# The front of a two-expert router reordered, and an operand split moved from VectorE to ScalarE

### Which function is being tuned?

```python
def _L0_ffn_ref(x, sw1, swg, sw2, rw1, rwg, rw2, Wg, Wdown, Wup, biases):
    ...
    shared = x2 @ sw1.T * _sqrelu(x2 @ swg.T) @ sw2.T
    xl = x2 @ Wdown.T
    ...
    for e in range(E):
        ye = xl @ rw1[e].T * _sqrelu(xl @ rwg[e].T) @ rw2[e].T
        acc = acc + w_dense[:, e:e + 1] * ye
    return (shared + acc @ Wup.T).reshape(b, s, d)

def _L1_ffn_ref(x, Wsh_up, Wsh_down, Wrt_up, Wrt_down, W_router):
    ...
    sh_mid = gelu(einsum('th,ehd->ted', xt, Wsh_up))
    shared_out = einsum('ted,edh->th', sh_mid, Wsh_down)
    probs = softmax(xt @ W_router)
    top_v, top_i = top_k(probs, K_TOP)
    gate = sum(one_hot(top_i, E_rt) * top_v[..., None], axis=1)
    rt_mid = gelu(einsum('th,ehd->ted', xt, Wrt_up))
    routed_out = einsum('ted,edh->th', rt_mid * gate[:, :, None], Wrt_down)
    return (shared_out + routed_out).reshape(B, S, H)

x = x + _L0_xattn_ref(8, 256, 512, L0_xattn_time_decay, L0_xattn_time_first, _layernorm(x), ctx_2048)
x = x + _L0_ffn_ref(_layernorm(x), ...)
x = x + _L1_xattn_ref(_layernorm(x), ctx_2048, ctx_2048, ...)
x = x + _L1_ffn_ref(_layernorm(x), ...)
```

### What does the change do?

In the latent stage the copy that makes the high part of the expert's weights moves from VectorE to ScalarE; the subtraction for the low part stays on VectorE, one step later. In the router's stage the raw weights of router and shared expert are loaded during the output stage before it and are all copied first by ScalarE; all statistics come first; the normalized rows have two buffers and the turned rows four banks; the members are marked group by group; the planning steps for the first and second choice are joined; TensorE's products of the shared expert for group 2 and for two tiles of group 1 go from ahead of the slots to behind them. The diff is cut to its core: dropped lines are declarations, memory places and renamed semaphores.

```diff
+            def high_weights(e, i):
+                act.wait_ge(w_loaded[i], (e - i) * 8 + 16)
+                act.activation(wp[i][0][:, :], raw[:, i], ACT.Copy).then_inc(w_hi, 1)
+            latent_hi(0)
+            high_weights(0, 0)
+            for g in range(1, NG):
+                latent_hi(g)
             def hi(n, m):
                 act.wait_ge(hid_ready, n + 1)
                 wait_count(act, down_done, n - 3)
...
                     act.activation(relu2[:, m % 2], relu[:, m % 2], ACT.Square).then_inc(relu2_ready, 1)
+                    if m % HALVES == DOWN_LAG and not (last and m > HALVES):
+                        i = m // HALVES
+                        wait_count(act, down_done, (e + i) * HALVES)
+                        high_weights(e + i + 1, (i + 1) % 2)
             pair_of_experts(0)
-            with act.Fori(1, E0 // 2) as pair:
+            with act.Fori(1, E0 // 2 - 1) as pair:
                 e = 2 * pair
                 pair_of_experts(e)
+            pair_of_experts(E0 - 2, last=True)
             for m in range(2 * HALVES - SPLIT_LAG, 2 * HALVES):
                 hi((E0 - 2) * HALVES + m, m)
...
-            def split_weights(e, i):
-                dve.wait_ge(w_loaded[i], (e - i) * 8 + 16)
-                dve.tensor_copy(wp[i][0][:, :], raw[:, i]).then_inc(w_hi, 1)
+            def low_weights(e, i):
                 dve.wait_ge(w_hi, e + 1)
                 dve.tensor_tensor(wp[i][1][:, :], raw[:, i], whole(wp[i][0][:, :]), ALU.subtract).then_inc(w_lo, 1)
...
+                    if m % HALVES == DOWN_LAG + 1 and not (last and m > HALVES):
                         i = m // HALVES
-                        wait_count(dve, down_done, (e + i) * HALVES)
-                        split_weights(e + i + 1, (i + 1) % 2)
+                        low_weights(e + i + 1, (i + 1) % 2)
             latent_lo(0)
-            split_weights(0, 0)
+            low_weights(0, 0)
             for g in range(1, NG):
                 latent_lo(g)
...
+def load_shared(eng, kept, io):
+    first, rest = kept.shared_loaded
+    eng.dma_start(kept.shared_raw[:, 0, 0:KD * E1].rearrange("p (k e) -> p k e", k=KD),
+                  io["w_router"].rearrange("(k p) e -> p k e", p=P)).then_inc(first, 16)
+    for k in range(KD):
+        eng.dma_start(kept.shared_raw[:, 1 + k, :], io["wsh_up"][k * P:(k + 1) * P, :]).then_inc(rest, 16)
+    for j in range(2 * HID // P):
+        eng.dma_start(kept.shared_raw[:, 1 + KD + j, :], io["wsh_down"][j * P:(j + 1) * P, :]).then_inc(rest, 16)
...
         @block.sync
         def _(sp):
             split.load(sp)
+            load_shared(sp, kept, io)
...
+            xn = early.sb("xn3", [P, 2, GT, D])
...
+        norm_bank = turn_bank + row_bank
...
-            split.load(sp)
...
+            def norm_factors(g):
+                part = slice(g * GT, (g + 1) * GT)
+                pool.wait_ge(meanvar_ready, g * GT + GT)
+                pool.tensor_scalar(vareps[:, part], meanvar[:, part, 1], LN_EPS, None, ALU.add).then_inc(vareps_ready, 1)
+                pool.tensor_scalar(minus_mean[:, part], meanvar[:, part, 0], -1.0, None, ALU.mult).then_inc(vareps_ready, 1)
+                pool.wait_ge(vareps_ready, 2 * g + 2)
+                pool.tensor_tensor(rstd[:, part], vareps[:, part], minus_half[:, part], ALU.pow).then_inc(rstd_ready, 1)
+                pool.wait_ge(rstd_ready, g + 1)
+                pool.tensor_tensor(offset[:, part], minus_mean[:, part], rstd[:, part], ALU.mult).then_inc(offset_ready, 1)
+            pool.memset(minus_half[:, :], -0.5).then_inc(half_set, 1)
+            for part in w_route:
+                pool.memset(part[:, :, E1:P].bitcast(F32), 0.0).then_inc(pad_set, 1)
+            pool.wait_ge(half_set, 1)
+            norm_factors(0)
+            split.on_pool(pool, range(1))
...
-            norm.on_pool(pool, 3)
+            norm_factors(1)
+            split.on_pool(pool, range(1, 3))
+            norm_factors(2)
+            split.on_pool(pool, range(3, 1 + KD))
+            norm_factors(3)
             split.on_pool(pool, range(1 + KD, len(split.parts)))
...
         def _(act):
             def normed_x(g):
-                for i in range(GT):
-                    wait_count(act, turned, (g - 1) * GT + i + 1)
-                    wait_count(act, row_stored[i], 16 * g)
-                    norm.rows_on_scalar(act, g, i, kept.x[:, g * GT + i, :], xn[:, i, :])
+                act.wait_ge(offset_ready, g + 1)
+                for i in range(GT):
+                    n = g * GT + i
+                    if g >= 2:
+                        act.wait_ge(turned, n - 2 * GT + 1)
+                        act.wait_ge(row_stored[g % 2][i], 16)
+                    act.activation(xn[:, g % 2, i, :], kept.x[:, n, :], ACT.Identity, scale=rstd[:, n:n + 1],
+                                   bias=offset[:, n:n + 1]).then_inc(normed, 1)
...
-            split.on_scalar(act, range(1))
+            split.on_scalar(act, range(len(split.parts)))
             normed_x(0)
-            split.on_scalar(act, range(1, 3))
+            normed_x(1)
             high_x(0)
-            normed_x(1)
-            split.on_scalar(act, range(3, 1 + KD))
+            normed_x(2)
             high_x(1)
+            normed_x(3)
             logits_copy(0)
-            normed_x(2)
+            high_x(2)
             turned_logits(0)
+            logits_copy(1)
+            high_x(3)
+            turned_logits(1)
+            logits_copy(2)
+            turned_logits(2)
             gelu(0, 0)
-            high_x(2)
-            logits_copy(1)
-            normed_x(3)
-            turned_logits(1)
-            gelu(0, 1)
-            high_x(3)
-            logits_copy(2)
-            split.on_scalar(act, range(1 + KD, len(split.parts)))
-            turned_logits(2)
-            gelu(0, 2)
             logits_copy(3)
             turned_logits(3)
-            gelu(0, 3)
-            for g in (1, 2):
-                for j in range(NH):
-                    gelu(g, j)
+            for j in range(1, NH):
+                gelu(0, j)
+            for j in range(NH):
+                gelu(1, j)
             act.wait_ge(shifted, 2)
             act.activation(flat(probs[:, :, :]), flat(logits[:, :, :]), ACT.Exp).then_inc(exped, 1)
...
-            for j in range(NH):
-                gelu(LAST, j)
+            for g in range(BEFORE, NG):
+                for j in range(NH):
+                    gelu(g, j)
...
-                norm.meanvar_alone_on_vector(dve, g)
+                for n in range(g * GT, (g + 1) * GT):
+                    dve.bn_stats(stats[:, n, :], kept.x[:, n, :]).then_inc(stats_ready, 1)
+                for n in range(g * GT, (g + 1) * GT):
+                    dve.wait_ge(stats_ready, n + 1)
+                    dve.bn_aggr(meanvar[:, n, :], stats[:, n, :]).then_inc(meanvar_ready, 1)
...
-            def members(found):
+            def members(g, found):
+                part = slice(g * GT, (g + 1) * GT)
                 dve.wait_ge(plan, found)
-                on(dve.tensor_copy(choice[:, :, :], index8[:, :, 0:2].rearrange("p j c -> p c j")))
-                dve.wait_ge(set_pool, 2)
-                for c in range(2):
-                    last = step.tick(dve.tensor_tensor(picked[:, c], along(expert_no[:, :], NT, 1),
-                                                       along(choice[:, c], E1, 2), ALU.is_equal))
-                dve.wait_ge(plan, last)
-                dve.tensor_tensor(member[:, :, :], picked[:, 0], picked[:, 1], ALU.add).then_inc(member_ready, 1)
+                on(dve.tensor_copy(choice[:, :, part], index8[:, part, 0:2].rearrange("p j c -> p c j")))
+                on(dve.tensor_tensor(picked[:, :, part], along(along(expert_no[:, :], GT, 1), 2, 1),
+                                     along(choice[:, :, part], E1, 3), ALU.is_equal))
+                dve.tensor_tensor(member[:, part], picked[:, 0, part], picked[:, 1, part], ALU.add).then_inc(member_ready, 1)
...
-            def plan_slots():
+            def plan_tiles():
                 on(dve.tensor_tensor(wide[:, 0:E1, :], along(counts[:, :, NT - 1], NT, 2), along(tile_ends[:, 0:NT], E1, 1),
                                      ALU.is_gt))
                 on(dve.tensor_reduce(tiles[:, :], wide[:, 0:E1, :], AX_X, ALU.add))
                 on(dve.tensor_tensor_scan(slot_end[:, :], all_ones[:, 0:E1], tiles[:, :], 0.0, ALU.mult, ALU.add))
-                step.tick(dve.tensor_scalar(slot_limit[:, :], slot_end[:, :], float(SLOTS), None, ALU.min))
                 on(dve.tensor_tensor(slot_start[:, :], slot_end[:, :], tiles[:, :], ALU.subtract))
...
+            def place():
+                part = wide[:, 0:2 * NT, :].rearrange("p (c j) e -> p c j e", c=2)
+                on(dve.tensor_tensor(part, picked[:, :, :, :], along(base[:, :, :], 2, 1), ALU.mult))
+                on(dve.tensor_reduce(rank[:, :, :], part, AX_X, ALU.add))
```

(211 more changed lines are left out.)

76 lines of the change are left out of this document (10 added, 66 removed).

### Where does the old version spend its time?

One profiled execution on the slowest core, in us unless ns is written; L12 is line 12 of the kernel. 1 busy time (PEld: TensorE's weight loads), 2 busy tenths in 40 slices (PEclk: granted clock), 3 DMA queues, 4 the chain that ended last, 5 costly groups with the idle time before them and its releaser, 6 DMA issues. The chain is left out here.

```text
span 1148.4 us, 14655 instructions
## 1 busy us (share of the span) xinstructions
PE 938.2 (82%) x4164; PEld 727.3 (63%) x4165; DVE 707.3 (62%) x1208; ACT 490.2 (43%) x886; POOL 385.9 (34%) x330
## 2 busy tenths in 40 slices
PE   1257767989999999984987896895798899999993
PEld 1145655767777777762776674683676666667672
DVE  5988997567777777765541785864574233233246
ACT  3435424267777777762334453434621211111110
POOL 4422100057777777773000001104201222122165
PEclk9978879989999999996999898897999899999997
DMA  6210000031221212203001101004122475774368
GB/s 221 65 37 24 13 1 1 9 141 58 101 80 70 100 70 81 100 0 101 1 1 32 69 37 38 1 1 148 74 74 92 136 228 194 237 228 130 109 198 259
DMA packets 37255, 102.16 MB, mean 89 GB/s; under 512 B 5136, under 2 KB 6160, under 8 KB 34640
## 3 DMA queue, kind: packets, MB, share of 16 engines
q1 hardware_dynamic: 22832, 66.76, 16.6%
q0 software_dynamic: 6320, 20.71, 6.3%
q10 hardware_dynamic: 8064, 14.21, 3.4%
HBM read 80.82 MB, written 20.84 MB: 89 GB/s over the span
## 5 line engine op out<-in xcount | busy, mean ns | idle before, releaser
L764 POOL TENSOR_TENSOR expert_hid<-expert_prod,expert_gates 128x512 f32<-128x512 f32 x128 | 212.4, 1665 | 72.3 <-DVE expert_prod L831 71.2
L831 DVE TENSOR_TENSOR expert_prod<-up,expert_relu 128x512 f32<-128x512 f32 x128 | 88.3, 690 | 70.4 <-ACT expert_relu L793 70.4
L1965 DVE COPY slot_y<-row 128x512 f32<-128x512 f32 x47 | 32.5, 692 | 137.4 <-PE row L2154 137.4
L1719 POOL DMA_INDIRECT slot_rows<-xn_scratch,slot_token x47 | 45.0, 958 | 199.9 <-PE turn L2128 147.5
L788 ACT ACTIVATE expert_relu<-gate 128x512 f32<-128x512 f32 x128 | 76.7, 599 | 67.9 <-PE gate L61 67.9
L822 DVE TENSOR_TENSOR expert_hidp_lo<-expert_hid,expert_hidp_hi 128x512 fp32r<-128x512 f32 x128 | 96.0, 751 | 0.1
L2144 PE MATMUL up<-w_ring,slot_xt 128*128 x376 | 93.1, 391 | 3.2 <-DVE slot_xt L1958 2.4
L2154 PE MATMUL row<-w_ring,slot_mid_t 128*128 x188 | 88.4, 593 | 0.6 <-ACT slot_mid_t L1778 0.6
L781 ACT ACTIVATE expert_hidp_hi<-expert_hid 128x512 fp32r<-128x512 f32 x128 | 80.0, 625 | 4.0 <-POOL expert_hid L764 1.9
L793 ACT ACTIVATE expert_relu<-expert_relu 128x512 f32<-128x512 f32 x128 | 79.5, 621 | 0.1
L2144 PEld LDWEIGHTS up<-w_ring,slot_xt 128*128 128x128 f32 x376 | 69.0, 194 | 15.0 <-issue 6.6
(11 more groups left out here) (368 smaller groups left out, 2375.7 us busy)
## 6 DMA issues: line engine op xcount, KB each, us to landing
expert_gates<-gate_scratch SPq DMA_DIRECT2D x16, 1024.0 KB, 5.3
y_scratch<-slot_y ACTq DMA_DIRECT2D x47, 256.0 KB, 3.9
w_ring<-in_wrt_up SPq DMA_DIRECT2D x16, 512.0 KB, 3.9
w_ring<-in_wrt_down SPq DMA_DIRECT2D x16, 512.0 KB, 5.5
expert_raw<-in_experts SPq DMA_DIRECT2D x16, 384.0 KB, 3.1
x_rows<-in_x SPq DMA_DIRECT2D x4, 1024.0 KB, 5.2
ctx_t<-in_ctx_t SPq DMA_DIRECT2D x4, 1024.0 KB, 5.3
ctx_raw<-in_ctx_t SPq DMA_DIRECT2D x4, 1024.0 KB, 4.9
```

Source lines behind the costliest of these rows:

```text
L764: pool.tensor_tensor(hid[:, m % 4], prod[:, m % 2], gates[:, i, g * GW:(g + 1) * GW], ALU.mult).then_inc(hid_ready, 1)
L831: dve.tensor_tensor(prod[:, m % 2], up_bank[m % 2][:, :], relu2[:, m % 2], ALU.mult).then_inc(prod_ready, 1)
```

### What were the times without the change?

| what | before |
|---|---|
| device time, median of 3 | 1150.87 us (1148.48 to 1153.02) |
| the profiled execution: its own time, its span | 1150.16 us, 1148.4 us |
| TensorE busy | 938.2 us (82%) |
| VectorE busy | 707.3 us (62%) |
| ScalarE busy | 490.2 us (43%) |
| GpSimd busy | 385.9 us (34%) |
| mean granted TensorE clock | 0.932 of full speed |

### What was expected?

The prediction took TensorE's order of work as the bound, with no work removed. Latent experts 16 us plus earlier slots 31 us minus a longer tail 3 us gave 44 us saved: 1108 us, range 1096 to 1122.

### Did it help?

Run time went down by 3.6%.

| what | before | after |
|---|---|---|
| device time, median of 4 | 1151.22 us (1148.48 to 1153.02) | 1109.14 us (1106.85 to 1113.26) |
| ratio to before, 95% interval | | 0.964 (0.9606 to 0.9675) |
| the profiled execution's span | 1148.4 us | 1107.1 us |
| mean granted TensorE clock | 0.932 | 0.952 |

A forecast was written before the change was run, and what follows sets the result against it.

The forecast's parts named there:

- The latent term: Latent experts: moving the weights' high copy to ScalarE saves about 1.0 us at 15 changes of expert, 15 to 16 us.
- The feared other way: Latent experts and router: ScalarE paces experts (+15), front gains only what it moved (-16), tail pays all (+16): 1166 us.
- The front: Router's start to the slots: counts 18 to 20 us earlier, slots starting about 31 us earlier.
- the products' 16 us: Between counts and slots: six units of shared expert's products moved behind the slots, 16 us, some given back in waits.
- The tail: Behind the last slot: TensorE about fills it with 48 instead of 32 us of products; end 3 to 4 us later.

### Why was the prediction right in its sum and wrong in one term?

**Main cause.** The kernel is 41.3 us shorter by its span because the first slot's products start 79.3 us after the router's start instead of 113.9: 34.6 us. Of these, 20.2 us are won up to the counts and 14.4 between the counts and TensorE's sum of the token numbers. Three parts of the change were undone alone. With the shared expert's products put back ahead of the slots the first slot came 17.1 us later and the kernel took 1124.15 us, 15.0 more than the changed one. With the weights loaded in the router's stage the first slot came 8.4 us later (1115.38 us). With one buffer of rows, two banks and ScalarE's order to suit it came 10.4 us later (1116.26 us). So each of the three is needed. Their sum, 35.9 us, is near the 34.6 measured, but that is partly chance: the products were put back at a later place than they had before the change, the late load costs 8.2 us up to the counts in the new order, where in the old one ScalarE waited 1.77 us for it ahead of the first high parts, and at least two further parts were not undone alone. One is TensorE's counting, which no longer stands behind two of the shared expert's down tiles (it starts 0.8 us after its input is ready, 5.9 before). The other is the joined planning: from the counts to the last input of the sum VectorE needs 19.8 us instead of 29.4. TensorE takes that input 4.2 us late, so the estimate from these rows is that joining gave at most 5.4 of the 9.6 us.

**The latent term: the step that failed.** The prediction said that moving the weights' high copy to ScalarE frees VectorE of 1.66 us per expert and saves about 1.0 us at each of 15 changes of expert, 15 to 16 us. The latent stage became 5.3 us shorter, and an expert takes 17.01 us against 17.40 before. Eight steps of 2.05 us are 16.4 us, so about 1.0 us was lost per expert before and 0.6 still is. With the old split alone the kernel took 1116.13 us, 7.0 more than the changed one, part of it behind the latent stage. The row of 1.66 us was read as the copy's own cost. It was mostly waiting: the copy started 0.43 us into a GpSimd multiplication of 1.67 us, and the first copy of the stage, when GpSimd has nothing to do, takes 0.56 us. In the changed kernel the subtraction meets the multiplication instead, and takes 2.05 us instead of 0.96. VectorE is thus held 2.05 us per expert instead of 1.66 + 0.96 = 2.62: 0.57 us freed, not 1.66. With GpSimd multiplying only 128 of each 512 columns, its instruction was halved, the subtraction took 1.22 us and the latent stage 270.7 us instead of 282.0. In both kernels the subtraction ends 0.8 us after GpSimd's instruction, which shows that the wait is for its end.

This is what the Trainium skill, SBUF — State Buffer, "Who interferes with whom", states: a VectorE instruction with two inputs in this memory contends with a GpSimd instruction that reads it, and whoever comes first holds the shared port pair for the whole instruction. This case's traces agree, 2.05 us against 0.96. By that section a copy in a two-port mode contends as well, which fits the copy's 1.66 against 0.56 us.

**ScalarE as the new limit.** The feared other way, ScalarE pacing the experts with the copy added, did not come. The copy took 0.84 us (0.9 predicted), and after it TensorE's steps kept their 2.05 us.

**The front.** Predicted: counts 18 to 20 us earlier; measured 20.2. Predicted: slots 31 us earlier after the router's start; measured 34.6 by the first products, 37.2 by the first copied rows. Here a part of the reasoning was off in kind. The prediction had the first rows' low parts waiting for the weights; they are not earlier at all with the weights there (12.2 us after the start, 11.2 before). Before, the weights held ScalarE's first high parts for 2.9 us (1.77 of wait, 1.15 of copies); now ScalarE copies all nine weight parts and normalizes two groups ahead of them. The gain is in the groups behind. The prediction also expected some of the products' 16 us back in waits for the joined planning steps. Little came: TensorE waits 0.58 us for the first gather, and 1.57 us for a result of VectorE's that stands behind planning steps, where before it waited 3.16 us at such a place. The products have to be out of the way for the earlier plan to count: with them put behind the sum of the token numbers these numbers were just as early, 69.0 us after the start, and the slots began 17.1 us later.

**The tail.** Predicted 3 to 4 us longer, measured 2.3. Before, TensorE did 144 matrix instructions in it at a granted clock of 0.84, and the fetches back kept the pace: GpSimd issued the 32 of them from 3.0 to 44.3 us behind the last slot's result, nearly all with 0.30 us between two. Now TensorE does 216 at 0.99. With the products put back ahead of the slots, the tail was 54.0 us, that of before. So 16.4 us of products (72 instructions at 0.228 us) cost 2.3 us there.

**What nobody forecast.** The stretch between the latent stage and the router's start, unedited but for the added load, became 3.4 us shorter. The load isn't the reason, as it took 261.3 us without it too. With the old latent stage put back it took 263.1 us; the changed kernel and the four others with the new latent stage took 260.3 to 261.3, the one before 264.3. Why the new latent stage should make the stages behind it faster stays open: the granted clock in the three stages falls and rises at slightly different places from kernel to kernel, and there is one trace of each. The sum, 44 us predicted and 42.1 measured by the medians, is so close partly by luck: the latent term was 10 us too large, the front 3.6 too small, and 3.4 and 1.7 us came from stretches to which the prediction gave nothing.

### What carries over to other kernels?

The time in a row is not the work of its instruction: compare it with the shortest instruction of the same form, and where it is longer, look at what the neighbouring engine is doing, before moving it. If the wait belongs to something that two engines share, the next instruction can inherit it, as here; a shorter partner took most of it away, and another place for it was not tried. Independent work that fills TensorE ahead of a chain should stand where TensorE is otherwise idle; here 16.4 us of products delayed the slots by 17.1 us when they stood right ahead of them and cost 2.3 us behind them. Inputs that depend on nothing can be loaded a stage early: this one cost 8.4 us on the path, and nothing in the stretch that took it in (260.9 us with it, 261.3 without).

### What did the runs show of the hardware that wasn't expected?

- VectorE's 128x768 subtraction of two tiles takes 0.96 us alone, 2.05 us when it starts 0.44 us into a GpSimd multiplication of 1.67 us, and 1.22 us when it starts 0.43 us into one of 0.84 us. In the last two cases it ends 0.82 and 0.81 us after GpSimd's instruction: it waits for the other's end and doesn't share. VectorE's product, which reads one of its inputs from PSUM, took 0.68 to 0.69 us while a GpSimd multiplication ran.
- It goes both ways: the first multiplication of the stage took 1.28 us, and those in its midst, where VectorE's hidden split is under way as they start, 1.67 us. With 128 instead of 512 columns it took 0.46 us at the shortest and 0.82 us on average.
- The order of arrival decides who waits: the hidden split that starts just before a multiplication takes 0.68 us, and the one that starts in its midst 1.18 us.
